# Lowering dropped scores on GpSimd ahead of the exponential for tiles 0 to 3, six norms on ScalarE, and a new order, in a two-layer attention and expert kernel

## The chip, the cores and the metric

The kernel runs on one core of a Trainium2 chip, in one launch. The metric is the device time of one execution in microseconds, as a median of several runs. The engines are TensorE (PE; its weight loads are PEld), VectorE (DVE), ScalarE (ACT), GpSimd (POOL) and SyncE (SP), which here issues most of the DMAs.

## The reference

Four batches of 256 rows with 256 features pass through two layers; the memory `ctx` has 1601 rows per batch. Cut to what matters:

```python
# layer 0: cross-attention with a mask, then two of eight experts per row
x = x + softmax(where(mask, LN(x) @ ctx.T / 16, -1e30)) @ ctx
p = softmax(LN(x) @ Wr); w, idx = top_k(p, 2); w = w / sum(w)
x = x + sum over the two: w_i * (silu(LN(x) @ Wg[i]) * (LN(x) @ Wu[i])) @ Wd[i]
# layer 1: cross-attention over the 54 best memory rows of each row
s = coef * (LN(x) @ Wq.T) @ ctx.T
thr = top_k(s, 54)[..., -1:]
s = where(s < thr, -inf, s)
x = x + (softmax(s) @ ctx) @ Wo.T
# layer 1: feed-forward with activations quantised per row, weights quantised
x = x + bitlinear(gelu(bitlinear(x, w1)), w2)
```

## The kernel before

The 1024 rows are eight tiles of 128 (t = 0 to 7; tiles 2b and 2b+1 belong to batch b). Every engine's program comes from one string, `ORDER`: a list of steps such as `cut.0.0` (operation, then its numbers), from which each engine takes its own steps in the order in which they stand. An engine does them strictly in that order, and waits by semaphores that count the finished steps of an operation. SyncE takes the loads and stores, TensorE the products and transposes, ScalarE the copies out of PSUM and the functions, VectorE the statistics, searches and residual updates, GpSimd small one-column steps, the indirect DMAs and, in the second half of the experts, the multiplication of the two branches (`mul.1.j`).

*Layer 0.* The scores of a tile come in four chunks of about 400 columns (`s1.t.c`; `xT` transposes the normalised rows of two tiles, `xTe` copies them). `s1e` adds the mask, which `mask.b` on ScalarE has turned from bytes into numbers. `exp1`, transposes (`pT`, copied by `pTe`) and the product with memory (`pvm`) follow. Then come norm, router, rank and positions (`pos`), and the scatter of the rows (`scat`) into lists per expert. The experts run in two halves (tiles 0 to 3, tiles 4 to 7) of 15 expert tiles each: load (`xgl`), transpose (`xgT`), gate and up products (`GU`), `silu`, a copy of the up branch (`upc`), `mul`, `down`, copy (`ye`) and store (`yst`). Two gathers per tile (`gat.t.0` and `.1`) bring the rows back, and `upd.t.0` and `.1` add them.

*Layer 1.* Per tile: statistics (`stats`, `aggr`, `var`), `rstd` on GpSimd by a power, `norm` as (x − mean)·rstd, transpose, query product (`qT`), scores (`s3.t.c`), copied by ScalarE into `row3` (`s3e`). VectorE finds the threshold: `pairH` and `pairL` put the larger and the smaller of the two half rows into `fold`, then seven rounds of the eight largest (`maxH`) with six replacements (`repH`) go over the first half, four (`maxL`) and three (`repL`) over the second, 801 elements each; `merge` and `thr` give the 54th largest. `exp3` takes the exponential of all scores on ScalarE, less the maximum (`nmax`), and `cut` on VectorE multiplies it with (score ≥ threshold), adds up the row (`sum3`) and writes it into `row3`. Transposes (`pT.3`), products with memory (`pvm.3`), the output product (`wo`) and the residual (`x3`, with the reciprocal sum of `rc3`) follow, then the quantised feed-forward: `cent` and `sq4` to `xmul` and `q4`, `up`, `gelu`, `gmul`, `h4T`, `dn`, `fin`, `store`.

`fold` and the candidates have two places, by t % 2; `row3` has four, by t % 4. Tiles 0 to 3 keep their exponentials in `fold` (tile under `EARLY`), the others in `row1`. So the pairs of tile t+2 wait until `cut` of tile t has read `fold`. `warm` steps are products of an identity that nobody reads. `NORM_ROWS[3]` gives one tile to each norm of layer 1.

Of the kernel before, what the change touches and what calls it, by code (L numbers as in the profile page):

```python
# [80 lines left out]
pTe.1.0.2 pvm.1.0.1 s1.2.2 pT.1.0.3 s1e.2.0 wload.1 r1.0 pTe.1.0.3 pvm.1.0.2 norm.1.2 s1e.2.2 pT.1.1.0 s1.2.3 pT.1.1.1
pvm.1.0.3 x1.0 pTe.1.1.0 s1e.2.3 s1.2.1 pTe.1.1.1 rstd.1.3 s1e.2.1 s1.3.1 pvm.1.1.0 max1.2 exp1.2 pT.1.1.2 s1.3.2
pTe.1.1.2 pT.1.1.3 wqa.1 ldk.1.2.2 s1e.3.1 s1e.3.2 ldk.1.2.1 pvm.1.1.1 pT.1.2.0 pvm.1.1.2 ldv.1.1.0 pTe.1.1.3
pvm.1.1.3 pTe.1.2.0 s1.3.0 x1.1 s1.3.3 s1e.3.0 ldv.1.1.1 pT.1.2.1 stats.2.0 aggr.2.0 wqs.1 s1e.3.3 ldk.1.2.3 xT.1.2
xTe.1.2 pvm.1.2.0 pTe.1.2.1 wqb.1 mask.2 ldk.1.2.0 ldv.1.1.2 pT.1.2.2 ldv.1.1.3 zero ldv.3.0.1 pT.1.2.3 s1.4.1
pTe.1.2.3 var.2.0 max1.3 rstd.2.0 s1.4.2 exp1.3 wload.2 r1.1 pTe.1.2.2 pvm.1.2.1 s1e.4.1 pvm.1.2.2 s1e.4.2 norm.2.0
pT.1.3.0 pTe.1.3.0 pvm.1.2.3 pT.1.3.1 pTe.1.3.1 s1.4.0 pT.1.3.2 s1e.4.0 s1.4.3 x1.2 pvm.1.3.0 s1e.4.3 pTe.1.3.2 max1.4
pT.1.3.3 pTe.1.3.3 xT.2.0 pvm.1.3.1 ldv.1.2.0 wqa.2 coef_e exp1.4 ldk.3.0.3 pvm.1.3.2 ldv.1.2.1 pvm.1.3.3 s1.5.3 x1.3
s1.5.1 xTe.2.0 ldv.3.0.3 ldv.3.0.0 norm.1.3 pT.1.4.0 ldk.3.0.0 ldv.1.2.3 stats.2.1 s1e.5.3 s1.5.0 pTe.1.4.0 ldk.1.3.3
router.0 pT.1.4.1 pTe.1.4.1 ldv.1.2.2 ldk.3.0.2 ldk.1.3.1 aggr.2.1 s1e.5.1 var.2.1 rstd.2.1 norm.2.1 rt1.0 xT.2.1  # L90
# [10 lines left out]
silu.0.6 exp1.6 s1.7.2 xgl.0.11 GU.0.7 yst.0.3 xgTe.0.8 mul.0.6 pT.1.6.0 xgT.0.9 ye.0.5 down.0.6 wd.0.8 silu.0.7
yst.0.4 ye.0.6 mul.0.7 xgTe.0.9 pTe.1.6.0 xgl.0.10 GU.0.8 xgT.0.11 pT.1.6.1 wg.0.9 silu.0.8 down.0.7 wd.0.9 ye.0.7
wg.0.10 xgl.0.12 yst.0.6 xgTe.0.11 mul.0.8 GU.0.9 s1.7.0 xgT.0.10 s1e.7.2 s1e.7.0 silu.0.9 mul.0.9 down.0.8 pTe.1.6.1
yst.0.5 egap.1 xgTe.0.10 wd.0.10 max1.7 xgl.0.14 wg.0.11 rstd.2.2 pT.1.6.2 ye.0.8 GU.0.10 exp1.7 silu.0.10 down.0.9
xgl.0.13 pTe.1.6.2 wd.0.11 GU.0.11 ye.0.9 mul.0.10 yst.0.7 xgT.0.12 silu.0.11 wg.0.12 norm.2.2 wd.0.12 wg.0.13
down.0.10 yst.0.8 xgTe.0.12 xT.2.2 xgT.0.13 GU.0.12 wd.0.13 wg.0.14 ye.0.10 xTe.2.2 xgTe.0.13 mul.0.11 xgT.0.14
yst.0.9 silu.0.12 mul.0.12 down.0.11 xgTe.0.14 rt2.1 ldv.1.3.3 GU.0.13 ye.0.11 silu.0.13 down.0.12 wd.0.14 coef
mul.0.13 r1.3 GU.0.14 ye.0.12 down.0.13 silu.0.14 mul.0.14 pT.1.6.3 yst.0.10 ye.0.13 pT.1.7.0 down.0.14 yst.0.11
ldv.1.3.2 yst.0.12 ye.0.14 pvm.1.6.0 pvm.1.6.1 pTe.1.6.3 pvm.1.6.2 yst.0.13 yst.0.14 gat.1.0 gat.1.1 gat.0.0 gat.0.1
pvm.1.6.3 pTe.1.7.0 pT.1.7.1 pT.1.7.2 pTe.1.7.1 upd.1.0 x1.6 router.2 rt1.2 pT.1.7.3 pTe.1.7.3 upd.1.1 upd.0.0  # L110
stats.3.1 pvm.1.7.0 gat.2.0 pTe.1.7.2 egap.2 upd.0.1 aggr.3.1 var.3.1 stats.3.0 aggr.3.0 gat.3.1 var.3.0 pvm.1.7.1
rstd.3.1 rstd.3.0 norm.3.1 upd.2.0 pvm.1.7.2 pvm.1.7.3 norm.3.0 x1.7 xT.3.0 stats.2.3 xT.3.1 gat.2.1 gat.3.0 xTe.3.0
aggr.2.3 xTe.3.1 qT.0 qTe.0 var.2.3 qT.1 qTe.1 rstd.2.3 norm.2.3 upd.2.1 upd.3.0 stats.3.2 xT.2.3 s3.0.2 rt2.2 xTe.2.3
router.3 s3.0.1 ldv.3.2.1 upd.3.1 stats.3.3 aggr.3.3 aggr.3.2 s3e.0.2 var.3.3 ldv.3.2.0 rt1.3 egap.3 var.3.2 rt2.3
rank.1 s3.0.0 rstd.3.3 s3e.0.1 pos.1 rstd.3.2 s3.0.3 scat.7.0 s3e.0.0 s3e.0.3 norm.3.2 wg.1.0 s3.1.2 norm.3.3 xT.3.2
# [1355 lines left out]
```

## Time and profile before

| | |
|---|---|
| median of 3 runs | 407.01 us (406.35 to 410.8) |
| profiled execution | 405.84 us, span 404.0 us |
| TensorE busy | 363.2 us (90%) |
| VectorE busy | 285.7 us (71%) |
| ScalarE busy | 188.4 us (47%) |
| GpSimd busy | 70.9 us (18%) |
| mean granted TensorE clock | 0.987 |

The span runs from the first to the last instruction of the profiled execution; the execution's time has 1.84 us more around it. A share of busy time is a mean over stages that differ, so the rows further down are taken by stage.

### The profile page before, as it was taken

To read this page: it belongs to the slowest core of one execution; us is meant where nothing else is said; L and a number is where in the kernel's file an instruction comes from. 1 tells how busy PE (TensorE), PEld (TensorE's weight loads), DVE (VectorE), ACT (ScalarE), POOL (GpSimd) and SP (SyncE) were. 2 spreads that over 40 slices of the span, in tenths; PEclk is the share of its full clock that TensorE was granted. 3 is DMA by queue.
4 is the path that set the end of the run, shared out by engine and by line. 5 is a ranking of instruction groups with operands and counts; after the bars stand their busy time and mean duration, and the time that the engine had idled before them with its cause. 6 is when DMAs were issued, how large, how long until landed. Compare 5 with 4: busy or idle time off the path is not lost.

```text
span 404.0 us, 7043 instructions
## 1 busy us (share of the span) xinstructions
PE 363.2 (90%) x2244; PEld 292.9 (72%) x2250; DVE 285.7 (71%) x698; ACT 188.4 (47%) x355; POOL 70.9 (18%) x151
## 2 busy tenths in 40 slices
...
GB/s 214 308 228 102 240 348 318 297 277 183 291 320 279 268 213 82 127 211 227 258 271 243 324 306 264 210 163 6 177 106 197 8 8 66 29 239 1 74 26 52
DMA packets 70811, 76.41 MB, mean 189 GB/s; under 512 B 5356, under 2 KB 69496, under 8 KB 70776
## 3 DMA queue, kind: packets, MB, share of 16 engines
...
q0 software_dynamic: 1536, 4.20, 3.0%
...
q14 instruction: 17, 0.14, 0.1%
HBM read 66.91 MB, written 9.04 MB: 188 GB/s over the span
## 4 chain that ended last, share of the span: by engine, by line
PE 56%; DVE 22%; DMA 8%; issue 7%; SPq 2%; ACT 2%; POOL 1%; POOLq 0%; ACTq 0%; DVEq 0%
PE S L945 16%; PE GU L1028 11%; PE A L972 10%; PE O L1038 5%; DVE cand_h L1311 4%; PE A L976 4%; PE T L959 4%; DVE fold L1323 3%; DVE cand_l L1318 3%; DMA wg_ring<-Wu 2%; DMA ys<-y_sb 2%; DMA yg<-ys,idx_u 2%; DVE fold L1328 2%; DMA x_res<-x 2%; DVE row L1347 2%
## 5 line engine op out<-in xcount | busy, mean ns | idle before, releaser
L1028 PEld LDWEIGHTS GU<-xgT,wg_ring 128*128 128x128 f32 x480 | 56.7, 192 | 7.4 <-issue 5.3
L1028 PE MATMUL GU<-xgT,wg_ring 128*128 128x128 f32 x480 | 59.3, 277 | 3.0 <-DMA wg_ring<-Wu 1.3
L695 ACT ACTIVATE pT<-T 128x512 f32<-128x512 f32 (+1 forms) x64 | 32.5, 513 | 47.1 <-PE T L959 41.7
L1311 DVE MAX8 cand_h<-fold 128x8 f32<-128x801 f32 x56 | 54.4, 982 | 0.1
L945 PE MATMUL S<-k_sb,qT 128*128 128x400 f32 (+2 forms) x128 | 49.2, 525 | 3.9 <-issue 1.7
L976 PEld LDWEIGHTS A<-pT,v_sb 128*128 128x128 f32 (+1 forms) x416 | 49.4, 193 | 4.2 <-issue 2.3
L976 PE MATMUL A<-pT,v_sb 128*128 128x128 f32 (+1 forms) x416 | 51.3, 277 | 1.3 <-ACT pT L695 0.7
L972 PE MATMUL A<-v_sb,pT 128*128 128x256 f32 (+1 forms) x208 | 48.5, 380 | 0.0
L945 PE MATMUL S<-k_sb,xT 128*128 128x400 f32 (+2 forms) x128 | 47.3, 504 | 0.9 <-DVE mx1c L1157 0.9
L1323 DVE MATCH_REPLACE8 fold<-cand_h,fold 128x801 f32<-128x801 f32 x48 | 46.8, 977 | 0.0
L1157 DVE CUSTOM_DVE_ANT_0 row<-S,mask_add 128x400 f32<-128x400 f32 (+2 forms) x32 | 17.9, 570 | 35.3 <-PE S L945 23.1
L972 PEld LDWEIGHTS A<-v_sb,pT 128*128 128x128 f32 (+1 forms) x208 | 38.2, 190 | 6.2 <-issue 0.6
L945 PEld LDWEIGHTS S<-k_sb,qT 128*128 128x128 f32 x128 | 24.1, 199 | 19.9 <-issue 5.3
L959 PE MATMUL T<-ident,row 128*128 128x128 f32 (+1 forms) x208 | 33.0, 278 | 5.3 <-DVE row L1347 2.6
L945 PEld LDWEIGHTS S<-k_sb,xT 128*128 128x128 f32 x128 | 23.2, 192 | 14.9 <-DVE mx1c L1157 2.3
L959 PEld LDWEIGHTS T<-ident,row 128*128 128x128 f32 (+1 forms) x208 | 25.3, 143 | 11.5 <-issue 5.2
L1038 PE MATMUL O<-wd_ring,hid 128*128 128x256 f32 x120 | 31.3, 383 | 1.2 <-ACT y_sb L723 0.8
L1318 DVE MAX8 cand_l<-fold 128x8 f32<-128x801 f32 x32 | 31.5, 984 | 0.0
L709 ACT ACTIVATE hid<-GU 128x256 f32<-128x256 f32 x30 | 11.5, 384 | 36.4 <-PE GU L1028 36.4
L594 POOL TENSOR_TENSOR rstd<-var_eps,minus_half 128x2 f32<-128x2 f32 (+1 forms) x16 | 10.2, 640 | 101.4 <-DVE var_eps L1131 101.4
L771 ACT ACTIVATE row<-S 128x400 f32<-128x400 f32 (+2 forms) x32 | 16.1, 505 | 23.6 <-PE S L945 23.6
L1248 DVE TENSOR_TENSOR hid<-hid,GU 128x256 f32<-128x256 f32 x15 | 6.3, 420 | 27.0 <-ACT hid L709 27.0
...
## 6 DMA issues: line engine op xcount, KB each, us to landing
...
```

What stands on the lines that cost most here:

```text
L695: act.activation(pT[0:r, i % NPT, :, :].rearrange("p a s -> p (a s)")[:, 0:w], t_bank("pT", *key)[0:r, 0:w], ACT.Copy).then_inc(pTe_done, 1)
L771: act.activation(row3[:, t % 4, c0:c0 + w], s_bank("s3", t, c)[:, 0:w], ACT.Copy) \
L945: mm = pe.matmul(s_bank(*step)[:, 0:w], lhs[:, k, :], k_sb[:, l // 2, c, k, 0:w], start=k == 0, stop=k == KC - 1)
L959: mm = pe.transpose(t_bank(*step)[0:r, a * P:(a + 1) * P], src[:, m * P:m * P + r], ident[:, :])
L972: mm = pe.matmul(A_bank[:, 0:D], pT[0:r, j, a, :], v[0:r, a, :], start=m == 0, stop=m == NMC - 1)
L976: mm = pe.matmul(A_bank[:, o * P:(o + 1) * P], v[0:r, a, o * P:(o + 1) * P], pT[0:r, j, a, :], start=m == 0 and o == 0, stop=m == NMC - 1 ...
L1028: mm = pe.matmul(gu_bank(*key)[:, a * F + f * P:a * F + (f + 1) * P], wg_ring[:, w % NWG, a, k, f * P:(f + 1) * P], cols[:, k, :], start=k ...
L1038: mm = pe.matmul(O_bank[:, 0:D], hid[:, i % NHID, f, :], wd_ring[:, w % NWD, f, :], start=f == 0, stop=f == F // P - 1)
L1157: dve.tensor_tensor_reduce(out=row1[:, t % 2, c0:c0 + w], in0=s_bank("s1", t, c)[:, 0:w], in1=mask_add[:, c0:c0 + w], scale=1.0, scalar=BE ...
L1311: dve.max(cand_h[:, t % 2, 8 * r:8 * r + 8], fold[:, t % 2, 0:HALF]).then_inc(maxH_done, 1)
L1318: dve.max(cand_l[:, t % 2, 1 + 8 * r:9 + 8 * r], fold[:, t % 2, HALF:RW]).then_inc(maxL_done, 1)
L1323: dve.match_replace(part, cand_h[:, t % 2, 8 * r:8 * r + 8], part, BELOW_ALL).then_inc(repH_done, 1)
```

## The change

For tiles 0 to 3 `cut` is gone. In its place stand four steps `msk.t.0` to `.3` on GpSimd, one per chunk of some 400 columns: each writes (score < threshold)·(−3e38) into `fold` and adds it to the score in `row3`. `exp3` of these tiles waits for all four, takes the exponential in place in `row3` and gives the row's sum by its accumulator; `pT.3` and `rc3` wait for `exp3`. The pairs of tile t+2 wait for the masks and for `nmax` of tile t.

The norms of tiles 2 to 7 in layer 1 are done by ScalarE as rstd·x + shift, with shift = −mean·rstd from a new GpSimd step, `shift.t`; `var.3.t` goes from VectorE to GpSimd for all eight tiles. `ORDER` is new for every engine except SyncE, whose 206 steps stand as before. VectorE has 435 steps instead of 453, ScalarE 334 instead of 328, GpSimd 133 instead of 103. With the steps in the new order, ScalarE changes its function set 14 times instead of 18; the first half of the experts has none inside, the second two more (`egap.3`).

```diff
+POOL_MASK = (0, 1, 2, 3)
+ACT_NORM = (2, 3, 4, 5, 6, 7)
...
-ldx.0 stats.1.0 aggr.1.0 var.1.0 rstd.1.0 norm.1.0 warm.11 xT.1.0 xTe.1.0 ldx.2 ldk.1.0.3 ldk.1.0.1 warm.10 s1.0.1
-ldk.1.0.2 s1.0.2 mask.0 ldx.3 ldx.1 ldk.1.0.0 ldv.1.0.0 fixed stats.1.2 stats.1.1 s1e.0.1 ldv.1.0.1 s1.0.0 s1e.0.2
...
+ldx.0 ldx.2 ldk.1.0.3 ldk.1.0.1 ldk.1.0.2 ldx.3 ldx.1 mask.0 stats.1.0 ldk.1.0.0 warm.11 ldv.1.0.0 aggr.1.0 var.1.0
+fixed stats.1.2 rstd.1.0 norm.1.0 xT.1.0 warm.10 xTe.1.0 s1.0.1 ldv.1.0.1 ldv.1.0.3 ldv.1.0.2 s1.0.3 s1e.0.1 stats.1.1
...
+ldv.3.2.1 rstd.3.0 ldv.3.2.0 gat.3.1 norm.3.0 upd.1.1 pvm.1.7.3 xT.3.0 x1.7 gat.2.1 xTe.3.0 upd.3.0 qT.0 stats.2.3
...
+maxH.1.1 merge.0 down.1.1 repH.1.1 xgTe.1.3 s3e.2.0 xgl.1.5 xgT.1.7 thr.0 ye.1.1 maxL.1.0 GU.1.3 wd.1.4 msk.0.3
+silu.1.2 xgl.1.6 upc.1.2 maxH.1.2 wg.1.5 s3.2.3 repH.1.2 nmax.0 silu.1.3 mul.1.2 upc.1.3 yst.1.0 msk.0.2 maxH.1.3
...
+maxL.1.1 silu.1.5 xgl.1.10 silu.1.4 mul.1.5 xgTe.1.6 wg.1.7 ye.1.3 pairH.2 mul.1.4 down.1.5 repL.1.1 yst.1.3 ye.1.5
...
+ldk.3.2.2 maxH.2.3 pT.3.0.0 silu.1.9 pT.3.0.1 wg.1.11 upc.1.9 pTe.3.0.0 merge.1 thr.1 repL.2.0 ye.1.7 msk.1.1 down.1.8
+repH.2.3 GU.1.10 wd.1.11 maxL.2.1 msk.1.2 wg.1.12 maxH.2.4 pvm.3.0.0 silu.1.10 mul.1.9 ye.1.8 repL.2.1 ldk.3.2.1
+pTe.3.0.1 yst.1.7 msk.1.3 upc.1.10 repH.2.4 xgT.1.11 ldv.3.0.2 xgT.1.12 down.1.9 maxL.2.2 ldk.3.2.3 egap.3 msk.1.0
+xgl.1.13 xgTe.1.11 rt2.3 xgTe.1.12 wd.1.12 GU.1.11 ye.1.9 s3e.3.2 wg.1.13 pairH.3 GU.1.12 repL.2.2 maxH.3.0 silu.1.11
+xgT.1.14 upc.1.11 pvm.3.0.1 silu.1.12 maxH.2.5 mul.1.11 xgTe.1.14 mul.1.10 repH.3.0 down.1.10 repH.2.5 exp3.1 pT.3.0.3
...
+repL.3.1 ye.1.13 pTe.3.1.1 msk.2.1 yst.1.13 down.1.14 maxH.3.3 pvm.3.1.0 ye.1.14 rt2.2 pTe.3.1.2 yst.1.14 msk.2.2
...
+repH.3.4 gat.4.1 x3.0 pvm.3.1.2 rc3.1 sq4.0 gat.5.1 pTe.3.1.3 pT.3.2.0 gat.5.0 upd.4.0 pvm.3.1.3 maxH.3.5 aTe.1
+ldv.3.2.3 cent.0 gat.7.0 upd.4.1 wo.1 ldv.3.3.0 pTe.3.2.0 stats.3.4 aggr.3.4 pvm.3.2.0 x3.1 var.3.4 rstd.3.4 sq4.1
+shift.4 gat.7.1 norm.3.4 upd.5.0 ldv.3.3.2 xT.3.4 upd.5.1 xTe.3.4 repH.3.5 gat.6.0 qT.4 maxL.3.3 va4.1 qTe.4 gat.6.1
+stats.3.5 cent.1 s3.4.3 upd.7.0 rc3.2 maxH.3.6 va4.0 rs4.1 s3.4.0 upd.7.1 rs4.0 s3e.4.3 xabs.0 xabs.1 upd.6.0 s3.4.1
+s3e.4.0 stats.3.7 merge.3 aggr.3.5 xmx.1 xinv.1 xdeq.1 upd.6.1 var.3.5 s3.4.2 thr.3 rstd.3.5 xmx.0 s3e.4.1 xinv.0
...
+s3.5.3 repH.4.1 nmax.3 repL.4.1 warm.6 s3e.5.3 ldk.3.3.3 s3e.5.2 ldk.3.3.1 maxH.4.2 exp3.3 pairH.5 repH.4.2 pT.3.3.1
...
+def counted(op, where):
+    return {step: i + 1 for i, step in enumerate(step for step in STEPS if step[0] == op and where(*step[1:]))}
+
+
+VAR = counted("var", lambda l, u: l < 3)
+VAR3 = counted("var", lambda l, u: l == 3)
+NORM = counted("norm", lambda l, u: l < 3 or u not in ACT_NORM)
+NORM3 = counted("norm", lambda l, u: l == 3 and u in ACT_NORM)
...
+        def row_taken(t):
+            return (msk_add, max(n("msk", t, c) for c in range(NKC))) if t in POOL_MASK else (cut_done, n("cut", t, CUTS[t][-1]))
...
+        def norm_sem(l, u):
+            step = ("norm", l, u)
+            return (norm3_done, NORM3[step]) if step in NORM3 else (norm_done, NORM[step])
...
+                    if l == 3:
+                        pool.wait_ge(var3_done, VAR3["var", l, u])
+                    else:
+                        pool.wait_ge(var_done, VAR["var", l, u])
...
+                elif op == "var" and key[0] == 3:
+                    t = key[1]
+                    pool.wait_ge(aggr_done, n("aggr", *key))
+                    pool.tensor_scalar(var_eps[:, 2, t:t + 1], mv[:, 2, t, 1:2], EPS, None, ALU.add).then_inc(var3_done, 1)
+                elif op == "shift":
+                    t = key[0]
+                    pool.wait_ge(rstd_done, n("rstd", 3, t))
+                    pool.wait_ge(aggr_done, n("aggr", 3, t))
+                    pool.tensor_scalar(shift3[:, t:t + 1], mv[:, 2, t, 0:1], rstd[:, 2, t:t + 1], -1.0, ALU.mult, ALU.mult) \
+                        .then_inc(shift_done, 1)
+                elif op == "msk":
+                    t, c = key
+                    c0, w = KCHUNKS[c]
+                    pool.wait_ge(thr_done, n("thr", t))
+                    low, row = fold[:, t % 2, c0:c0 + w], row3[:, t % 4, c0:c0 + w]
+                    pool.tensor_scalar(low, row, thr3[:, t:t + 1], BELOW_ALL, ALU.is_lt, ALU.mult).then_inc(msk_done, 1)
+                    pool.wait_ge(msk_done, n("msk", t, c))
+                    pool.tensor_tensor(row, row, low, ALU.add).then_inc(msk_add, 1)
...
+                elif op == "norm" and step in NORM3:
+                    t = key[1]
+                    act.wait_ge(shift_done, n("shift", t))
+                    act.wait_ge(upd_done, n("upd", t, 1))
+                    if t >= TB:
+                        act.wait_ge(xT_done, n("xT", 3, t - TB))
+                    act.activation(x_row(3, t), x_res[:, t, :], ACT.Identity, bias=shift3[:, t:t + 1],
+                                   scale=rstd[:, 2, t:t + 1]).then_inc(norm3_done, 1)
...
+                    if t in POOL_MASK:
+                        act.wait_ge(*row_taken(t))
+                        act.activation(p_row(t)[:, 0:M], row3[:, t % 4, 0:M], ACT.Exp, bias=nmax3[:, t:t + 1],
+                                       accum_out=sum3[:, t, 0:1]).then_inc(exp3_done, 1)
+                        continue
...
+                        if t in POOL_MASK:
+                            pe.wait_ge(exp3_done, n("exp3", t))
+                        else:
+                            pe.wait_ge(cut_done, n("cut", t, u if len(CUTS[t]) > 1 else 0))
...
-                        dve.wait_ge(cut_done, n("cut", t - 2, CUTS[t - 2][-1]))
+                        dve.wait_ge(*row_taken(t - 2))
+                        dve.wait_ge(nmax_done, n("nmax", t - 2))
...
-                    dve.wait_ge(cut_done, max(n("cut", t, u) for u in CUTS[t]))
+                    if t in POOL_MASK:
+                        dve.wait_ge(exp3_done, n("exp3", t))
+                    else:
+                        dve.wait_ge(cut_done, max(n("cut", t, u) for u in CUTS[t]))
```

## Rows read from the trace of the kernel before

**Rows 1.** Windows by stage: stretch, sum, busy us of engines, clock, DMA, GB/s.

```profile
13.20:149.00 135.80, 134.45 (x751) 107.50 (x752) 51.80 (x202) 60.22 (x109) 12.15 (x14) 1.00 0.81 263
...
174.00:261.60 87.60, 81.73 (x552) 68.99 (x551) 80.46 (x127) 44.04 (x98) 24.52 (x30) 1.00 0.82 264
261.60:277.50 15.90, 13.47 (x64) 9.53 (x64) 14.90 (x37) 4.68 (x13) 7.05 (x10) 0.89 0.38 119
277.50:377.50 100.00, 82.05 (x560) 66.83 (x565) 99.81 (x188) 51.20 (x89) 8.60 (x24) 0.97 0.27 85
```

**Rows 2.** Timeline of the start, ScalarE and TensorE: start, length, instruction, idle before.

```profile
8.31 0.60 ACT L680 ACTIVATE xT<-T 128x512 f32<-128x512 f32 x1 [3.08 <-PE T L927]
10.43 1.54 ACT L660 ACTIVATE mask_add<-mask_u 128x1601 bf16<-128x1601 uint8 x1 [1.52 <-DMA mask_u<-mask]
...
9.05 3.25 PE L945 MATMUL S<-k_sb,xT 128*128 128x400 f32 x8
13.20 7.00 PE L945 MATMUL S<-k_sb,xT 128*128 128x402 f32 x20 [0.90 <-DVE mx1c L1157]
```

**Rows 3.** Windows again, for the granted clock (ahead of the DMA share).

```profile
9.00:13.20 4.20, 3.30 (x10) 1.58 (x9) 1.29 (x5) 1.54 (x1) 0.00 (x0) 1.00 0.99 345
268.00:274.00 6.00, 5.74 (x20) 3.96 (x21) 6.00 (x16) 1.15 (x3) 3.15 (x5) 0.72 0.24 66
324.00:330.00 6.00, 4.95 (x28) 3.48 (x28) 6.00 (x10) 4.38 (x8) 1.12 (x4) 0.74 0.00 0
```

**Rows 4.** Timeline of TensorE around two falls of its clock.

```profile
267.34 0.41 PE L927 MATMUL T<-ident,xn 128*128 128x128 f32 x2 [1.62 <-DVE xn L1146]
...
323.48 0.85 PE L959 MATMUL T<-ident,row 128*128 128x128 f32 x4 [2.60 <-DVE row L1347]
```

**Rows 5.** Waits of VectorE: waited for, us in total, times, longest.

```profile
DVE row L1347 <- ACT fold L782: 4.3, 2, 2.7
```

**Rows 6.** Timeline of VectorE, search of tiles 0 to 4 and updates.

```profile
174.00 0.99 DVE L1304 TENSOR_TENSOR fold<-row 128x801 f32<-128x801 f32 x1
...
212.79 0.97 DVE L1323 MATCH_REPLACE8 fold<-cand_h,fold 128x801 f32<-128x801 f32 x1
...
261.63 0.48 DVE L1269 SCALAR_TENSOR_TENSOR x_res<-yg,w_top,x_res 128x256 f32<-128x256 f32 x1 [2.77 <-DMA yg<-ys,idx_u]
...
264.68 0.42 DVE L1119 BATCH_NORM_STATS2 bn<-x_res 128x6 f32<-128x256 f32 x1
...
266.78 0.41 DVE L1146 TENSOR_SCALAR xn<-x_res,mv,rstd 128x256 f32<-128x256 f32 x1
...
277.56 1.00 DVE L1302 TENSOR_TENSOR fold<-row 128x801 f32<-128x801 f32 x1 [1.03 <-ACT row L771]
```

**Rows 7.** Groups by line and shape: count, busy us, mean ns, idle before, releaser.

```profile
L1347 DVE SCALAR_TENSOR_TENSOR row<-row,thr,fold 128x1601 f32<-128x1601 f32 x4 | 7.5, 1878 | 4.3 <-ACT fold L782 4.3
...
L709 ACT ACT_TABLE_LOAD x6 | 7.7, 1283 | 0.1
L796 ACT ACTIVATE xn<-x_res,sum 128x256 f32<-128x256 f32 x6 | 3.0, 498 | 2.9 <-DVE x_res L1363 2.9
...
L623 POOL TENSOR_TENSOR hid<-hid,yg 128x256 f32<-128x256 f32 x15 | 12.4, 828 | 53.9 <-ACT yg L717 53.9
L637 POOL TENSOR_TENSOR gdeq<-gmx,wdeq 128x1 f32<-128x1 f32 x8 | 1.5, 192 | 8.8 <-DVE gmx L1430 8.8
L565 POOL TENSOR_SCALAR_AFFINE_SELECT ident_h<-ident_h 128x128 f16<-128x128 f16 x1 | 0.3, 294 | 0.1
```

**Rows 8.** Timeline of GpSimd, and one pass of VectorE beside it.

```profile
201.09 0.74 POOL L623 TENSOR_TENSOR hid<-hid,yg 128x256 f32<-128x256 f32 x1 [2.12 <-ACT yg L717]
...
219.20 1.15 DVE L1302 TENSOR_TENSOR fold<-row 128x801 f32<-128x801 f32 x1
...
220.35 1.49 POOL L623 TENSOR_TENSOR hid<-hid,yg 128x256 f32<-128x256 f32 x1 [0.85 <-ACT yg L717]
...
266.15 0.56 POOL L594 TENSOR_TENSOR rstd<-var_eps,minus_half 128x1 f32<-128x1 f32 x1 [1.81 <-DVE var_eps L1131]
```

More of the change, by code:

```diff
@@ L81 @@
[L81 to L90, printed above, removed]
@@ L101 @@
[L101 to L110, printed above, removed]
@@ L111 @@
[L111 to L115, printed above, removed]
@@ L141 @@
-gat.4.0 maxH.3.2 pT.3.1.3 pTe.3.1.2 pvm.3.1.2 cut.2.0 gat.4.1 x3.0 pT.3.2.0 repH.3.2 ldk.3.2.0 upd.4.0 pTe.3.1.3
-pvm.3.1.3 repL.3.2 gat.5.0 pTe.3.2.0 upd.4.1 cent.0 aTe.1 gat.5.1 pT.3.2.1 maxH.3.3 wo.1 gat.6.0 upd.5.0 pvm.3.2.0
-sq4.0 stats.3.4 upd.5.1 va4.0 aggr.3.4 stats.3.5 rs4.0 var.3.4 rstd.3.4 x3.1 ldv.3.2.2 aggr.3.5 gat.7.0 pTe.3.2.1
-xabs.0 sq4.1 norm.3.4 repH.3.3 warm.1 xT.3.4 xTe.3.4 qT.4 var.3.5 maxL.3.3 maxH.3.4 pT.3.2.2 xmx.0 gat.6.1 upd.7.0
-upd.6.0 repH.3.4 upd.6.1 qTe.4 ldv.3.2.3 rstd.3.5 norm.3.5 s3.4.1 s3e.4.1 s3.4.0 s3.4.3 s3e.4.0 stats.3.6 xinv.0
@@ L146 @@
-s3e.4.3 s3.4.2 maxH.3.5 aggr.3.6 gat.7.1 pTe.3.2.2 s3e.4.2 upd.7.1 repH.3.5 xT.3.5 xTe.3.5 nmax.3 qT.5 qTe.5 ldv.3.3.0
-stats.3.7 maxH.3.6 pairH.4 merge.3 xscl.0 ldv.3.3.2 s3.5.0 s3e.5.0 s3.5.2 cent.1 aggr.3.7 maxH.4.0 s3.5.3 pvm.3.2.1
-rc3.2 pairL.4 var.3.7 rstd.3.7 thr.3 var.3.6 maxL.4.0 repH.4.0 norm.3.7 exp3.3 xT.3.7 s3e.5.3 s3e.5.2 repL.4.0 s3.5.1
-xdeq.0 xmul.0 xTe.3.7 s3e.5.1 q4.0 rstd.3.6 maxH.4.1 norm.3.6 pT.3.2.3 pvm.3.2.2 maxL.4.1 cut.3.0 va4.1 q4e.0 repH.4.1
-pairL.5 pairH.5 maxL.5.0 qT.7 pTe.3.2.3 up.0.0 maxH.4.2 xabs.1 ldk.3.3.0 nmax.4 maxH.5.0 pvm.3.2.3 repL.5.0 pT.3.3.0
@@ new lines @@
+ldk.1.2.1 exp1.2 pT.1.1.2 ldv.1.1.0 pT.1.1.3 pvm.1.1.1 pTe.1.1.3 s1e.3.1 pTe.1.1.2 s1e.3.2 s1.3.0 ldv.1.1.1 s1.3.3
+s1e.3.0 xT.1.2 s1e.3.3 ldk.1.2.3 pT.1.2.0 xTe.1.2 ldk.1.2.0 max1.3 pvm.1.1.2 norm.1.3 mask.2 s1.4.2 ldv.1.1.2
+pTe.1.2.0 exp1.3 pT.1.2.2 pvm.1.1.3 s1.4.1 x1.1 ldv.1.1.3 coef_e stats.2.0 zero pTe.1.2.2 ldv.3.0.1 wqa.1 pvm.1.2.0
+pT.1.2.1 pvm.1.2.2 pTe.1.2.1 pT.1.3.0 wqs.1 pT.1.2.3 pvm.1.2.1 pTe.1.2.3 s1e.4.2 pTe.1.3.0 r1.1 s1e.4.1 aggr.2.0
+s1.4.0 pvm.1.2.3 s1.4.3 x1.2 var.2.0 wqb.1 rstd.2.0 pT.1.3.2 pvm.1.3.0 pTe.1.3.2 pT.1.3.1 ldv.1.2.0 pvm.1.3.2
```

170 lines of the change are left out of this document (93 added, 77 removed).

## The prediction

> **What bounds the kernel now.** I read first the busy times by stage [rows 1], then the timelines and waits around each stage's end. From 13.2 to 149 us TensorE is busy 134.45 of 135.80 us: what comes late ahead of it comes late at its end. From 174 to 261.6 us (the second half of the experts) TensorE still sets the pace, 81.73 of 87.60, with DMA at 0.82 and VectorE searching the thresholds of tiles 0 to 3 beside it. That search is early: VectorE ends it waiting 2.77 us for the first gathered expert row, at 261.63 [rows 6]. From there to 277.56 one chain runs: gathered rows of tile 4, update, statistics, norm, transpose, query product, scores, copies, and the first pass of tile 4's search. From 277.5 to 377.5 VectorE is busy 99.81 of 100.00: each microsecond of work taken off it here counts whole, and one taken off it ahead of 261.6 counts nothing unless a gathered row comes earlier. What is left up to 404.0 is latency of the last tiles. The reader should keep four places apart: start, experts, chain of tile 4, search of tiles 4 to 7.
>
> **Start: the mask ahead of the first transpose's copy.** ScalarE's new order begins with mask.0, then xTe.1.0; before it was the other way. mask.0 began at 10.43, after 1.52 us of waiting for its DMA, and took 1.54 [rows 2]; DMA order is unchanged, so it ends again at 12.0. xTe.1.0 (0.60), which ran at 8.31, then ends at about 12.6 and the first score matmul starts at 12.85, not 9.05 (0.14 us stood between the two before). Each chunk of 400 columns, four matmuls, takes about 1.3 us: before, two ran by 12.3 and, after 0.90 of waiting, five and more without a gap from 13.20; the seventh was through at 20.20. Seven from 12.85, at 1.35 each, end at 22.3: +2.1. That stats.1.2 now stands ahead of norm.1.0 lies inside this wait.
>
> TensorE then stands idle some 3.8 us (9.1 to 12.9), where it now stands 0.90. Its granted clock was 1.00 there [rows 3]. After 2.60 us of idleness ahead of 323.48 it averaged 0.74 over the next 6 us, and after 1.62 and then 0.52 around 267.34 it averaged 0.72 [rows 3, 4]: part of each stretch at the lower of its two levels (1.2 instead of 2.4 GHz), (1 − 0.72) × 6 = 1.7 us of full-speed work. I add +1.7; at best nothing. Given back: 1.35 us of idleness are left up to 149 us, and ScalarE has fewer changes of its function set among the first half's experts, each 1.28 [rows 1, 7]; I take −0.8. Start: **+3.0**, bounds +1.0 (no fall, more given back) and +4.5 (second fall, nothing back).
>
> **Between the halves.** var.3.*, rstd.3.* and shift.* of tiles 0 to 3 stand on GpSimd ahead of the scatters, and upd.3.0 stands on VectorE ahead of stats.2.3, which leads to the router and the first expert load. One update is 0.48 [rows 6], one small GpSimd operation 0.19 [rows 7]; the small ones fit into the wait for the positions. **+0.5**, 0 to +1.
>
> **Experts, second half: the masks on GpSimd.** Sixteen chunks, each a compare with scale and an add over 128×400. The trace has no such operation there. For the add: 0.73 at 256 elements undisturbed [rows 8] and 0.19 at one [rows 7] give 2.1 ns an element, so 1.03 at 400. The compare has one tensor input: the nearest row, 0.294 at 128 elements [rows 7], would give about 0.7 at 400; the upper end is 1.03. I take 0.8, a chunk 1.85, a tile 7.4, all 30 us. What queues behind a mask is the multiplication of the next expert tile. GpSimd stood idle 53.9 us ahead of fifteen of these, 3.6 each, waiting for ScalarE, [rows 7] and 2.1 ahead of the one at 201.09 [rows 8]. One chunk fits in such a gap, two (3.7) just don't, and two stand ahead of mul.1.5, mul.1.9 and mul.1.11. On VectorE, from the pairs at 174.00 to a pass at 212.79 stand 42 passes, 0.94 each [rows 6]; thr.0 now comes after 28, at some 200, and msk.0.3 and nmax.0 delay the multiplication of 201.09 by 1 us. Down products run an expert tile behind, so this is mostly covered. Two more table loads (egap.3), 1.28 each, fall here. The masks of tile 2 stand ahead of gat.4.0, but thr.2 stands twelve passes, 11 us, ahead of upd.4.0, so they are done. With the added accumulator read off the path: **+0.5**; −1 if the freed VectorE helps TensorE with earlier probabilities, +5 if the multiplications come late each time.
>
> **VectorE ahead of the first update.** Three cuts of 1.88 [rows 7] and 4.3 us of waiting for their exponentials [rows 5] go, 9.9 us. It becomes waiting for the gathered row, whose moment is TensorE's and the DMA's. Worth by itself: **0**. Five of the nine passes that tile 3 had between 261.63 and 277.56 now come ahead of it.
>
> **Chain of tile 4.** Before, after the first update (261.63), the statistics started at 264.68, behind another update and a pass, and the norm ended at 267.19, 5.56 after the update [rows 6]. Now stats.3.4 stands right behind upd.4.1 with one pass before it: statistics from 1.8 to 2.2 after the update, aggregate 0.1, variance on GpSimd 0.19, power 0.56, shift 0.2 (small operations of rows 7; the power took 0.56 at 266.15 [rows 8]), norm on ScalarE 0.50 against 0.41 [rows 6, 7], and some 0.4 of hand-overs: 4.2. **−1.4**: tile 4's search starts 14.5 after the update, not 15.9. What bounds it next is again the scores and their copies, not VectorE.
>
> **Search of tiles 4 to 7.** Off a full engine: the last cut, 1.88; two norms at 0.41 with their variances, 0.9 [rows 6]; merge.3, thr.3 and five small quantising steps, which now stand ahead of the start, at 0.1 to 0.2 each like other one-column operations, 0.8. **−3.6**. Their substitutes are covered by engines at half load (ScalarE 51.20, GpSimd 8.60 of 100). Added: pairs of tile 5 wait for the four masks and the negated maximum of tile 3. Four chunks with the small operations among them take 10 us from thr.3; pairH.5 stands eleven passes, 10.3 us, behind pairH.4, which itself comes some 2 us after thr.3: covered by 2 us. Beside each other the two engines slow down: the pair at 219.20 took 1.15 instead of 0.99, the multiplication at 220.35 1.49 instead of 0.73 [rows 6, 8]. Three pairs at 0.17 each: **+0.5**. By the Trainium skill, "SBUF — State Buffer", section Who interferes with whom, a VectorE instruction with two SBUF inputs and a GpSimd one that reads SBUF exclude each other for a whole instruction, while a VectorE instruction with one SBUF input doesn't contend. The two rows agree, and the multiplication beside a one-input pass stayed at 0.73; by the rule at its worst those three pairs would each wait a whole mask instruction, 3 us instead of 0.5, and the sum would be 409.
>
> **Tail.** The same operations in another order: 0, −1 to +1.
>
> **Sum.** +3.0 + 0.5 + 0.5 + 0 − 1.4 − 3.6 + 0.5 + 0 = −0.5 us. The span of the profiled run, 404.0, becomes 403.5, its time 405.84 becomes 405.3; the median of the runs shown (407.01) stands 1.17 above it, so **406.5 us**.
>
> **Rivals.** *Start recovered, faster.* If the lost 3 us come back, because the new order of TensorE fills the gaps of 149 to 174 and the experts, or because the mask's DMA lands earlier, the −4.5 of tile 4's chain and search stands alone, with up to 2 us more from the tuning of the tail: 400 to 403. For it: 5.9 us of idleness at the experts. Against: TensorE has 1.35 us left up to 149, and mask.0 can't start ahead of its data. 0.28.
>
> *GpSimd becomes the link, slower.* If the compare costs as much as the add, 1.03, and one of the two is blocked once per chunk by a VectorE pair or cut-like operation (0.75, the multiplication at 220.35), a chunk is 2.8. Two take 5.6 against a gap of 3.6: 2 us late at three places, 6 less about 1 that the order covers, and tile 3's masks end 1.4 late for pairH.5. That is +4 to +6: about 411.5. It decides from a chunk of about 2.4 us, where two overrun the gap by more than a microsecond. For it: 220.35. Against: the mean of all fifteen is 828 ns [rows 7], so few were blocked. 0.22.
>
> *The change only trades one wait for another.* Norm, variance and cut leave VectorE, but its search starts no earlier and the waits for ScalarE grow inside the full stretch; of −5.0 remain 1 to 2. Then 409 to 410. VectorE's 99.81 speaks against waits there, the many hand-overs between three engines for it. 0.15, and the forecast itself, 404 to 409, has 0.35.
>
> **Range and chances.** Four microseconds, 1%, is about what a measurement of this kernel can tell from no change. Faster than 403: 0.28. From 403 to 411: the forecast, the trade of waits: 0.50. Above 411: 0.22. With start +1.0 to +4.5, experts −1 to +5 and chain and search −7 to −2.5, the range that leaves out 0.2 is 400 to 412.5.
>
> **What would show it.** After: mask.0 first on ScalarE, ending near 12.0, then xTe.1.0; score matmuls without a gap from 12.9; a granted clock near half behind it. Rows of the masks with 0.8 and 1.0 us; chunks ahead of mul.1.5, 1.9 and 1.11 with TensorE's down product waiting for a GpSimd product at most about 1 us. VectorE's wait ahead of upd.4.0 near 7 us instead of 2.77, at about 265.6; tile 4's pairs 14.5 later; from there to the last threshold some 3.6 us less than before. Wrong it is if TensorE's start is not the one that the expert stage inherits, if mask rows exceed 1.2 us, or if pairH.5 is seen waiting for GpSimd.

## The result: 3.5% slower, and the profile after

The changed kernel takes 421.09 us (median of 4 runs, 420.07 to 421.88) against 407.92 (median of 4, 406.35 to 410.8): a ratio of 1.0353, 95% interval 1.031 to 1.0396. Forecast were 406.5 us, no change, and a range of 400 to 412.5, which misses it by 8.6 us. Ratios, here and below, are taken over the fast executions alone (those within 1.5% of the fastest of the same kernel) and medians over all, so a ratio need not be the quotient of the medians beside it. The profiled execution took 421.1 us, span 419.4 against 404.0: 15.4 us to find.

The first step is to lay the two traces beside each other at moments that both have, each the start of one instruction:

| moment | before | after | later by | of that, new |
|---|---|---|---|---|
| last output copy, first half of the experts (ye.0.14) | 149.09 | 153.91 | 4.82 | 4.82 |
| first scatter of the second half | 173.26 | 178.83 | 5.57 | 0.75 |
| last output copy, second half (ye.1.14) | 252.16 | 265.80 | 13.64 | 8.07 |
| first gathered row added (upd.4.0) | 261.63 | 275.48 | 13.85 | 0.21 |
| first pass of tile 4's search (pairH.4) | 277.56 | 290.97 | 13.41 | −0.44 |
| last threshold (thr.7) | 377.29 | 391.94 | 14.65 | 1.24 |
| end of the span | 404.0 | 419.4 | 15.4 | 0.7 |

The start and the second half of the experts hold 12.9 of the 15.4. The same by stages, as windows (columns as in rows 1): these three answer to the first, second and last of [rows 1].

```profile
12.79:153.90 141.11, 139.25 (x755) 109.81 (x756) 53.05 (x204) 52.54 (x102) 13.00 (x14) 1.00 0.78 252
178.67:274.50 95.83, 83.95 (x563) 70.67 (x561) 83.42 (x136) 47.84 (x105) 57.06 (x54) 1.00 0.75 241
290.97:391.94 100.97, 83.30 (x568) 70.41 (x568) 96.69 (x175) 49.40 (x88) 16.66 (x32) 0.95 0.27 85
```

In the second half of the experts GpSimd is busy 57 us, where it had 24.5; TensorE has about as much work as before (83.95 us for 81.73) and now 11.9 us without any, 5.9 before. In the search VectorE falls from 99.81 of 100.00 to 96.69 of 100.97: the work was taken off it, and it waits instead.

**The start.** The timeline of ScalarE and TensorE, as [rows 2]:

```profile
10.09 1.54 ACT L704 ACTIVATE mask_add<-mask_u 128x1601 bf16<-128x1601 uint8 x1 [4.63 <-DMA mask_u<-mask]
...
12.04 0.60 ACT L724 ACTIVATE xT<-T 128x512 f32<-128x512 f32 x1 [0.42 <-ACT mask_add L704]
...
12.79 11.75 PE L1002 MATMUL S<-k_sb,xT 128*128 128x400 f32 x28 [3.66 <-ACT xT L724]
```

The copy waits for the mask, the scores begin at 12.79, and seven chunks end at 24.54, 4.3 us behind the 20.20 of before. They also run slower, 28 matmuls in 11.75 us, where before 20 took 7.00. That is TensorE's clock. The first of these matmuls took 1007 ns, twice the median of 499, though the clock column shows 1.00 there: the clock records of this trace begin only at 17.03 us, and a stretch without one is shown as 1.00. By the durations the clock did not fall in the 3.66 us of idleness here; it had not risen yet. The products of the identity ahead of the wait took 422 ns each, the same as in the kernel before, whose records begin at full clock at 9.71. A kernel with the same start (e2 below) has records from 8.43 on. There the clock is up from 8.5 to 11.8 and the last of these products takes 273 ns; then, with TensorE idle since 8.9, it falls to the lower level, 0.50, and stays there until 18.67:

```profile
13.00:18.00 5.00, 4.67 (x7) 2.52 (x8) 1.40 (x6) 0.18 (x1) 0.00 (x0) 0.50 1.09 346
```

**The masks.** Groups by line and shape on GpSimd, as [rows 7], the compare and the add:

```profile
L637 POOL TENSOR_SCALAR fold<-row,thr 128x400 f32<-128x400 f32 x8 | 13.1, 1638 | 2.3 <-DVE thr L1402 2.2
L667 POOL TENSOR_TENSOR hid<-hid,yg 128x256 f32<-128x256 f32 x15 | 12.3, 828 | 18.8 <-ACT yg L769 16.4 <-ACT hid L761 2.4
...
L639 POOL TENSOR_TENSOR row<-row,fold 128x402 f32<-128x402 f32 x4 | 4.1, 1036 | 0.3
```

The add is 1.04 us, as worked out. The compare is 1.64, twice the 0.8 that was taken and well above the bound of 1.03. Its sixteen instances lie between 1.62 and 1.69, so nothing blocks it now and then: that is its length. A chunk, compare and add, is 2.7 us, not 1.85. What it does is read from the waits, here those of TensorE over the second half of the experts (waited for, us in total, times, longest), before:

```profile
PE O L1038 <- POOL hid L623: 0.4, 1, 0.4
```

and after:

```profile
PE O L1098 <- POOL hid L667: 8.6, 6, 2.6
```

One such wait in the timeline, GpSimd first, then the down product on TensorE:

```profile
257.64 1.65 POOL L637 TENSOR_SCALAR fold<-row,thr 128x399 f32<-128x399 f32 x1 [6.85 <-DVE thr L1402]
259.37 1.03 POOL L639 TENSOR_TENSOR row<-row,fold 128x399 f32<-128x399 f32 x1
260.36 0.72 POOL L667 TENSOR_TENSOR hid<-hid,yg 128x256 f32<-128x256 f32 x1
...
261.23 1.10 PE L1098 MATMUL O<-wd_ring,hid 128*128 128x256 f32 x4 [2.56 <-POOL hid L667]
```

The chunk starts at 257.64 because the threshold came 6.85 us after GpSimd had last worked; the multiplication behind it in the queue waits for the whole of the chunk, and TensorE for the multiplication. A mask that can't start holds the queue as well as one that runs.

VectorE waits for the masks too. The pairs of tiles 2 and 3 may not overwrite `fold` until the masks of tiles 0 and 1 are through, and stand for them 2.90 and 4.62 us, where the kernel before has no wait for GpSimd in this stage:

```profile
DVE fold L1363 <- POOL row L639: 7.5, 2, 4.6
```

The threshold of tile 2 comes 78.5 us after the first scatter, against 76.9 before, although two cuts are gone ahead of it.

**The search.** What VectorE waits for from 290.97 to 392 (before, from 277.56 on, nothing):

```profile
DVE fold L1363 <- ACT row L823: 4.1, 2, 3.8
DVE row L1408 <- ACT row L839: 1.4, 1, 1.4
DVE fin L1506 <- POOL gdeq L681: 1.3, 1, 1.3
DVE fold L1363 <- POOL nmax L671: 1.2, 1, 1.2
```

The 3.8 belongs to the chain ahead of pairH.4, so it lies before the stretch; 0.4, 1.4, 1.3 and 1.2 lie in it, 4.2 us of new waits against 2.9 us of work taken away (99.63 us of work before, between the same two moments). The last of them is tile 5's first pass, held up by nmax.3 behind the last mask of tile 3:

```profile
302.37 0.99 DVE L1363 TENSOR_TENSOR fold<-row 128x801 f32<-128x801 f32 x1 [1.18 <-POOL nmax L671]
```

### The profile page after: what moved, and what is told of

Its sections match the earlier page's. It is cut to its first block and busy times, and to the rows that moved or that the text cites. A ratio compares the mean times of both kernels' runs of the same rounds, so it can differ in the third digit from the quotient of the medians.

```text
span 419.4 us, 7081 instructions
## 1 busy us (share of the span) xinstructions
PE 367.5 (88%) x2250; PEld 297.4 (71%) x2250; DVE 279.8 (67%) x676; ACT 186.6 (45%) x361; POOL 118.8 (28%) x197
## 5 line engine op out<-in xcount | busy, mean ns | idle before, releaser
L1036 PE MATMUL A<-pT,v_sb 128*128 128x128 f32 (+1 forms) x416 | 54.2, 286 | 0.8 <-ACT pT L747 0.8
L1036 PEld LDWEIGHTS A<-pT,v_sb 128*128 128x128 f32 (+1 forms) x416 | 52.0, 201 | 3.1 <-ACT aT L846 1.0
L1002 PE MATMUL S<-k_sb,xT 128*128 128x400 f32 (+2 forms) x128 | 48.7, 519 | 3.7 <-ACT xT L724 3.7
L620 POOL TENSOR_TENSOR rstd<-var_eps,minus_half 128x2 f32<-128x2 f32 (+1 forms) x16 | 11.5, 721 | 101.7 <-DVE var_eps L1191 101.3
L1002 PEld LDWEIGHTS S<-k_sb,xT 128*128 128x128 f32 x128 | 24.8, 198 | 18.4 <-issue 6.0
L1098 PEld LDWEIGHTS O<-wd_ring,hid 128*128 128x128 f32 x120 | 20.5, 190 | 14.3 <-issue 10.8
L637 POOL TENSOR_SCALAR fold<-row,thr 128x400 f32<-128x400 f32 (+2 forms) x16 | 26.4, 1651 | 12.5 <-DVE thr L1402 12.2
```

Of the source, the lines that this page charges most:

```text
L637: pool.tensor_scalar(low, row, thr3[:, t:t + 1], BELOW_ALL, ALU.is_lt, ALU.mult).then_inc(msk_done, 1)
L1002: mm = pe.matmul(s_bank(*step)[:, 0:w], lhs[:, k, :], k_sb[:, l // 2, c, k, 0:w], start=k == 0, stop=k == KC - 1)
L1036: mm = pe.matmul(A_bank[:, o * P:(o + 1) * P], v[0:r, a, o * P:(o + 1) * P], pT[0:r, j, a, :], start=m == 0 and o == 0, stop=m == NMC - 1 ...
L1098: mm = pe.matmul(O_bank[:, 0:D], hid[:, i % NHID, f, :], wd_ring[:, w % NWD, f, :], start=f == 0, stop=f == F // P - 1)
```

## The experiments

Ratios are to the kernel before in the same job, and "before" below is its median there. Its single executions lay between 402 and 414 us over all jobs, so ratios with their intervals count more than times.

**e1: the start alone.** In `ORDER`:

```diff
-ldx.1 mask.0 stats.1.0 ... xTe.1.0 s1.0.1
+ldx.1 stats.1.0 ... xTe.1.0 mask.0 s1.0.1
```

> The kernel after with one step moved: on ScalarE mask.0 stands behind xTe.1.0 again. Theory A (the start's delay is passed on whole): the first half of the experts ends 4.8 us earlier than after, and the time falls by 4 to 5 us, to about 416.5. Theory B (the delay is absorbed further on, since the second half of the experts waits for GpSimd anyhow): the first half ends earlier, the time falls by less than 2 us, to 419.5 or more.

417.57 us, 1.0281 (1.0223 to 1.0339): 3.5 us off by the times, 2.9 by the ratios (0.72% of 407.9), between the two theories. The first score matmuls are back:

```profile
8.72 2.92 PE L1001 MATMUL S<-k_sb,xT 128*128 128x400 f32 x8 [0.34 <-ACT xT L723]
```

Its profiled execution, at 421.11 the longest of its five, had a 2.3 us wait for an expert load in the first half, so its stages are not compared.

**e2 and e3: shorter masks.**

```diff
-                    low, row = fold[:, t % 2, c0:c0 + w], row3[:, t % 4, c0:c0 + w]
+                    low, row = fold[:, t % 2, c0:c0 + 32], row3[:, t % 4, c0:c0 + 32]
```

(272 in place of 32 for e3.)

> The kernel after with masks of 32 columns in place of some 400 in every chunk (the rest of the scores isn't lowered, which changes the result); steps, waits and order are the same. Theory A (the length of GpSimd's mask instructions delays the expert multiplications and tile 5's pairs): TensorE's 8.6 us of waiting for GpSimd's product go, and the 1.2 us at tile 5's pairs; about 411.5. Theory B (the order and the hand-overs themselves cost it): 418 or more.

> The kernel after with masks of 272 columns in each chunk (the rest isn't lowered), so that a chunk takes about 1.85 us, the price that the prediction put on a whole one. If only that price was wrong, the wait of TensorE for GpSimd's product falls to 1 us or less and the time to about 413. If the masks hurt at this price too, 416 or more.

e2: 410.95 us, 1.0122 (1.0064 to 1.018). e3: 411.39 us, 1.0145 (1.008 to 1.0209). Theory A for e2, the first of the two outcomes for e3, and no difference between them: at 272 columns the masks are already covered, and the step from 272 to 400 columns costs 9.7 us by the times, 8.5 by the ratios. The compare and add of e2, then of e3, then e3's wait of TensorE:

```profile
L637 POOL TENSOR_SCALAR fold<-row,thr 128x32 f32<-128x32 f32 x16 | 6.5, 408 | 6.8 <-DVE thr L1402 6.5
L639 POOL TENSOR_TENSOR row<-row,fold 128x32 f32<-128x32 f32 x16 | 4.0, 253 | 1.3
```

```profile
L637 POOL TENSOR_SCALAR fold<-row,thr 128x272 f32<-128x272 f32 x16 | 19.4, 1211 | 6.6 <-DVE thr L1402 6.3
L639 POOL TENSOR_TENSOR row<-row,fold 128x272 f32<-128x272 f32 x16 | 12.2, 764 | 1.3
```

```profile
PE O L1098 <- POOL hid L667: 0.5, 1, 0.5
```

A chunk of 1.98 us leaves 0.5 us of the 8.6. In e3's profile the second half of the experts takes 79.4 us from first scatter to last copy, against 78.9 before and 87.0 after, and the search 97.8 against 99.7 and 101.0.

**e6: both taken out**, e1's order with e3's masks.

> The kernel after with both suspected costs taken out: mask.0 behind xTe.1.0, and masks of 272 columns (the rest isn't lowered). If the two causes are separate and whole, their gains add: 3.5 and 9.7 us off 421.1, 407.9, so 1 to 2 us above the kernel before in the same job. If they share a cause, 410 or more.

406.57 us against 408.21 for before, 0.9978 (0.9941 to 1.0015). 14.5 us are gone, where the two single gains add up to 13.2 (by the ratios 15.3 and 11.4), a difference within the intervals. Forecast were 1 to 2 us above the kernel before; the interval reaches from 2.4 us below to 0.6 above. So start and mask length are two separate causes, and together the whole loss. With a third of the masking left out this is no version to use; it also says that what is left of the change, even when its costs are gone, is worth nothing that can be told.

**e5: what makes the compare dear.** (Each line goes on with `.then_inc(msk_done, 1)`, as in the kernel after.)

```diff
+                    if c == 0: pool.tensor_scalar(low, row, thr3[:, t:t + 1], BELOW_ALL, ALU.is_lt, ALU.mult)
+                    elif c == 1: pool.tensor_scalar(low, row, thr3[:, t:t + 1], None, ALU.is_lt)
+                    elif c == 2: pool.tensor_scalar(low, row, -1.0, BELOW_ALL, ALU.is_lt, ALU.mult)
+                    else: pool.tensor_scalar(low, row, -1.0, None, ALU.is_lt)
```

> The kernel after with the compare in four forms, one per chunk: chunk 0 as it is (threshold per row, two operations), chunk 1 threshold per row and one operation, chunk 2 a constant threshold and two operations, chunk 3 a constant and one operation (chunks 1 to 3 don't lower the right scores). If the second operation makes the compare dear, chunks 1 and 3 take 0.8 to 1.0 us and chunks 0 and 2 1.65; if the threshold per row does, chunks 2 and 3 are the cheap ones; if neither, all take 1.65 and the engine's step per element in this form is the price.

Tile 0's four compares in the timeline, chunks 3, 2, 1 and 0:

```profile
206.65 1.25 POOL L644 TENSOR_SCALAR fold<-row 128x399 f32<-128x399 f32 x1 [3.17 <-DVE thr L1409]
...
210.01 1.58 POOL L642 TENSOR_SCALAR fold<-row 128x400 f32<-128x400 f32 x1
...
213.38 1.29 POOL L640 TENSOR_SCALAR fold<-row,thr 128x400 f32<-128x400 f32 x1
...
215.90 1.66 POOL L638 TENSOR_SCALAR fold<-row,thr 128x402 f32<-128x402 f32 x1
```

The second operation costs 0.33 to 0.37 us of 1.65, the threshold per row 0.04 to 0.08. One operation on a constant still takes 1.25: none of the three expectations in full, and the form itself is most of the price. One execution took 417.96 us.

**e4 and e10: the norms alone**, in the order of before, without masks (the setting against the kernel after, the order against the one before, with a `shift` behind each of the six powers).

```diff
-POOL_MASK = (0, 1, 2, 3)
+POOL_MASK = ()
-... rstd.3.2 ...
+... rstd.3.2 shift.2 ...
```

> The order of before, no masks, cuts as before; only the six norms on ScalarE, shift on GpSimd right behind each power, and the variances of layer 1 on GpSimd. Theory A (norms off a full VectorE are worth their time): 0.9 us off the search and up to 1 off tile 4's chain, about 406.3 against 407.9. Theory B (more hand-overs between three engines eat it): 408 to 409.

> e4 with one difference: the variances of layer 1 stay on VectorE, so that no GpSimd step waits for an aggregate ahead of a gather. If this queue was the loss of e4 (norm.3.1 stood 2.1 us waiting for its power between the halves), most of its 3.5 us are gone: within 1 us of before. If the norms on ScalarE are the loss, 408 to 410 again against 406 to 408 for before.

e4: 409.37 us against 405.83, 1.01 (1.004 to 1.016). e10: 407.48 against 407.58, 1.003 (0.999 to 1.0071). Between them stands only the place of the variances. In e4 the one on GpSimd waits for its aggregate and a gather stands between the two variances and the powers; norm.3.1 on VectorE is 2.1 us late:

```profile
159.99 0.25 POOL L622 TENSOR_SCALAR var_eps<-mv 128x1 f32<-128x1 f32 x1 [1.53 <-DVE mv L1182]
160.74 1.03 POOL L656 DMA_INDIRECT yg<-ys,idx_u  x1 [0.50 <-issue]
161.79 0.23 POOL L622 TENSOR_SCALAR var_eps<-mv 128x1 f32<-128x1 f32 x1
161.98 1.11 POOL L617 TENSOR_TENSOR rstd<-var_eps,minus_half 128x1 f32<-128x1 f32 x2
...
162.60 0.41 DVE L1203 TENSOR_SCALAR xn<-x_res,mv,rstd 128x256 f32<-128x256 f32 x1 [2.12 <-POOL rstd L617]
```

In e10 VectorE's whole waiting for powers from 150 to 180 us is 0.8 us, as before, against 3.2 in e4. The two intervals overlap, so the place of the variances is the likely cause of e4's loss and not a proven one. The new order of the changed kernel arranges this queue in another way and loses 0.75 us there.

**e7, e8, e9, e11: only what VectorE's full stretch could gain from.** e7 moves norms 6 and 7; e8 adds tile 3's masks, and e9 and e11 move what e8 and e9 show waiting (cut to the settings and the masks' buffer of e8; e7 has no masks):

```diff
+POOL_MASK = (3,)
+ACT_NORM = (6, 7)
-                    low, row = fold[:, t % 2, c0:c0 + w], row3[:, t % 4, c0:c0 + w]
+                    low, row = row1[:, t % 2, c0:c0 + w], row3[:, t % 4, c0:c0 + w]
```

> The order of before, with only norms 6 and 7 of layer 1 on ScalarE, shift.6 and shift.7 behind their powers on GpSimd, all variances on VectorE as before. If the loss of the six norms came from GpSimd's queue between the halves and ahead of tile 4, this has none of it and the search is 0.8 us shorter: 0.8 us faster than before, within what can be told. If each norm on ScalarE costs by itself, slower by 1 us.

> e7 with tile 3 alone masked by GpSimd, its lowered values in a buffer of their own so that tile 5's pairs don't wait for the masks; exp3.3 and the work that hangs on it stand some 10 us later. GpSimd has no multiplications there. VectorE's search loses 1.9 us of cut and 0.8 of norms: 2.7 us faster than before if nothing else is late, about 0.9933. If the later exponential holds up TensorE and the scores of tile 6, no gain or a loss of 2.

> e8 with the wait that it showed moved out of the way: VectorE stood 4.3 us waiting for the first gelu, so gabs.0, gmx.0, ginv.0 on VectorE, gmul.0 on ScalarE and h4T.0 on TensorE stand some five passes later. If that one wait was the loss, the 2.7 us taken off VectorE come out: 2 to 3 us faster than before. If the later exponential of tile 3 holds up the engines behind it in other places too, as slow as before or slower.

> e9 with its two new waits taken: sq4.2 on ScalarE stands ahead of the third copy of tile 3's transposes, so that GpSimd's power for tile 2 is ready when VectorE comes to xmx.2 (it stood 3.8 us for it), and xmx.2 and xinv.2 stand two passes later. If these waits were all that ate the 2.7 us, 1 to 3 us faster than before. If each mended wait only turns up at another place, no faster, and a mask of tile 3 on GpSimd doesn't pay in this order of the engines.

e7: 408.94 us against 408.21, 1.0007 (0.9964 to 1.005), no difference. In the traces of e7, e4 and e10 the search takes 99.07, 98.98 and 99.06 us, 0.7 less than the 99.73 before, about the 0.8 forecast for e7; in the whole time it can't be told. e8: 412.3, 1.0111 (1.005 to 1.0172). e9: 411.14, 1.0142 (1.0081 to 1.0203). e11: 409.99, 1.0067 (1.0034 to 1.01). The largest wait of VectorE in the search, first of e8, then of e9, then of e11:

```profile
DVE gabs L1481 <- ACT gel L881: 4.3, 1, 4.3
```

```profile
DVE xmx L1462 <- POOL rstd L684: 3.8, 1, 3.8
```

```profile
DVE gabs L1481 <- ACT gel L881: 1.4, 1, 1.4
```

Each wait goes or shrinks when its step is moved, but none is faster than before, and the intervals of e8, e9 and e11 overlap, so that a gain from one to the next is not shown. The profiled executions of e9 (406.27) and e11 (405.87) are the shortest of their six and twelve; what the others lose beyond them is not in these rows. In e11's profile the search takes 101.04 us against 99.73. VectorE's work in it falls by 1.45 us (99.63 to 98.18): 2.7 are taken off, and 0.8 come back by a pair that stood beside a mask (the remaining 0.4 is not assigned). Against that stand 1.4 us of waiting for the first gelu and 1.4 for tile 5's last score copy. GpSimd's add and next compare, and the pair between them:

```profile
287.42 1.06 POOL L633 TENSOR_TENSOR row<-row 128x400 f32<-128x400 f32 x1
288.46 2.36 POOL L631 TENSOR_SCALAR row<-row,thr 128x400 f32<-128x400 f32 x1
...
286.59 0.99 DVE L1362 TENSOR_TENSOR fold<-row 128x801 f32<-128x801 f32 x1 [1.37 <-ACT row L817]
287.51 1.82 DVE L1360 TENSOR_TENSOR fold<-row 128x801 f32<-128x801 f32 x1
```

The pair that began 0.09 us after an add took 1.82 instead of 0.99, and the compare that came behind it 2.36 instead of 1.64. No version here beats the kernel before.

## Why the prediction was wrong, step by step

Two of its own three signs of being wrong are there: mask rows above 1.2 us (1.64), and pairH.5 waiting for GpSimd (1.18 us).

**The price of the compare: the step that failed.** "The compare has one tensor input: the nearest row, 0.294 at 128 elements [rows 7], would give about 0.7 at 400; the upper end is 1.03." It takes 1.64. The row was of another form (a select on f16), and the upper end rested on the thought that one input can't cost more than two. From e2 and e3, (1211 − 408) / 240 = 3.3 ns a column for the compare against (764 − 253) / 240 = 2.1 for the add, which was right. The Trainium skill, "GPSIMD Engine Reference", section 3.1 Elementwise — side-by-side cycle accounting, puts a two-input addition at about 2.6 cycles an element, because its two inputs take turns at the read port, and a tight loop at best at 1.8. At the 1.2 GHz that it reckons with, 2.6 cycles are 2.2 ns, an estimate, and the addition's 2.1 agrees. The compare, with one input, is the dearer here, so the number of inputs does not settle the price; the measurement decides.

**Experts: +8.1, not +0.5.** The mechanism was named, gaps of 3.6 us that hold one chunk and not two, and so was the point from which it decides, a chunk of 2.4 us. With 2.7 it decided, with 1.98 (e3) it didn't. So the rival in which GpSimd becomes the link was the true one, at 0.22, and priced at 411.5. That its chunk of 2.8 was nearly right is luck: the reason given was a blocked instruction, and it was a slow form. Its cost of 4 to 6 us was too small. The three places with two chunks ahead, which it had named, cost TensorE 3.7 of the 8.6 us and one more 0.45; the other 4.5 were lost at two multiplications behind the masks of tile 2, which the prediction had not counted. Those masks were late with their threshold, and the step missed there is VectorE's: the prediction priced the pairs' wait for the masks at tile 5 alone, and the pairs of tiles 2 and 3 waited 7.5 us. In e3 this wait is gone and tile 2's threshold comes 71.9 us after the first scatter instead of 78.5. And the rival was set on top of a forecast that had gains in it which did not come.

**Start: +4.8, not +3.0.** Each part held in size: 12.79 for 12.85 forecast, 24.54 for some 24.0 with the clock's price in it. The clock's part is luck in this execution, since a fall was forecast and the clock had not risen yet; in e2 it did fall. The 1.00 of [rows 3], from which it reasoned, has no record behind it ahead of 9.71 either, and the first score matmul there took 900 ns. What failed is the −0.8 given back: nothing was, 4.3 us became 4.8 by 149 us. TensorE had 1.9 us of idleness in that stretch, so there was nothing to give back from. e1 returned 3.5 of it (2.9 by the ratios).

**Between the halves:** +0.75 for +0.5. **Ahead of the first update: +0.2 for 0, but not in the way that was forecast.** VectorE's new waits ahead of it are the 7.5 us for masks and 1.8 more for the first gathered row (4.6 us for 2.77; some 7 were forecast). The masks of tile 2, which the prediction had done in time, hold the gather itself, GpSimd before and after:

```profile
256.88 1.52 POOL L615 DMA_INDIRECT yg<-ys,idx_u  x1 [6.13 <-DMA ys<-y_sb]
```

```profile
268.93 1.04 POOL L639 TENSOR_TENSOR row<-row,fold 128x400 f32<-128x400 f32 x1
270.13 1.07 POOL L659 DMA_INDIRECT yg<-ys,idx_u  x1 [0.15 <-issue]
```

Before, the gather began 0.80 us after the last store had landed (256.08). After, that store landed at 267.90, so the masks held the gather by about 1.4 us, an estimate from these times. That the sum shows only 0.2 is luck: the store took 1.7 us to land instead of 3.5.

**Chain of tile 4: −0.4, not −1.4.** The statistics began 1.8 us after the update, as forecast, and the norm ended 4.7 after it, not 4.2, the power taking 0.84 us. Then the scores took 7.31 us instead of 6.76, at a mean granted clock of 0.77 instead of 0.83:

```profile
279.58 0.60 ACT L732 ACTIVATE xn<-x_res,shift,rstd 128x256 f32<-128x256 f32 x1 [0.59 <-POOL shift L630]
...
283.08 7.31 PE L1002 MATMUL S<-k_sb,qT 128*128 128x399 f32 x16 [0.70 <-ACT qT L812]
```

**Search: +1.2, not −3.1.** The work taken off VectorE was sized fairly, 2.9 us for 3.6. That it would come out as time was wrong: 4.2 us of waits took its place. This is the third rival, that the change only trades one wait for another, in this stage alone. One of the waits is the one that the prediction had called covered by 2 us, pairH.5 behind tile 3's masks: four chunks at 2.7 and the small steps among them overran the cover by 1.2. With shorter masks the search takes 97.8 us in e3's profile, 2.0 less than before, and 101.6 in e6's, so a gain in this stage is not shown.

**Engines side by side: nothing, not +0.5.** The pairs of tile 4 took 1.00 and 0.99 beside the masks; the add that began just after pairL.4 took 1.84 instead of 1.04:

```profile
290.19 1.64 POOL L637 TENSOR_SCALAR fold<-row,thr 128x400 f32<-128x400 f32 x1
291.92 1.84 POOL L639 TENSOR_TENSOR row<-row,fold 128x400 f32<-128x400 f32 x1
...
290.97 1.00 DVE L1363 TENSOR_TENSOR fold<-row 128x801 f32<-128x801 f32 x1 [3.75 <-ACT row L823]
291.88 0.99 DVE L1365 TENSOR_TENSOR fold<-row 128x801 f32<-128x801 f32 x1
```

By the Trainium skill, "SBUF — State Buffer", section Who interferes with whom, the second of two such instructions is blocked. The add here agrees, and so do the pair and the compare of e11 above. The pair at 290.97 doesn't: it began inside a running compare and was not slowed at all, nor was the first pair of e11, inside a compare from 285.69. In e5 one that began 0.87 us into a compare, itself held up by the pair ahead, took 1.31 us, so what decides here stays open. The 3 us that the rule at its worst would have cost VectorE did not appear.

**Tail:** +0.7, inside its bound.
